# Eight small steps moved from VectorE to GpSimd, the first weights loaded and folded in three pieces, and a separate program for the last two groups

**Trace summary.** The page is one execution under the profiler, slowest core; times in us unless marked ns, Lnnn a source line. Parts: engine busy times, 40 slices in busy tenths (PEclk is TensorE's granted clock), DMA queues, the critical chain, the costliest instruction groups (busy, mean ns, idle before and its releaser), DMA issues. The chain is left out here.

```text
span 2789.7 us, 49914 instructions
## 1 busy us (share of the span) xinstructions
PE 2641.5 (95%) x14624; PEld 2173.9 (78%) x14688; DVE 2396.5 (86%) x5638; ACT 1750.7 (63%) x3688; POOL 2058.8 (74%) x2880
## 2 busy tenths in 40 slices
PE   5999999999999999999999999999999999999985
PEld 4778877878877878877878877878877878877873
DVE  4588889988889988889988889988889888889885
ACT  4566666666666666666666666666666666666653
POOL 3367787877787877787877777877777877777866
PEclk9999999999999999999999999999999999999998
DMA  3000000000000000000000000000000000000000
GB/s 135 8 9 12 5 8 11 11 11 11 4 8 11 11 11 11 4 8 11 11 11 11 0 11 11 11 11 11 0 11 11 11 11 9 2 11 11 8 5 8
DMA packets 28182, 34.23 MB, mean 12 GB/s; under 512 B 2672, under 2 KB 27248, under 8 KB 27440
## 3 DMA queue, kind: packets, MB, share of 16 engines
q1 hardware_dynamic: 28144, 33.77, 3.7%
HBM read 25.37 MB, written 8.39 MB: 12 GB/s over the span
## 5 line engine op out<-in xcount | busy, mean ns | idle before, releaser
L1104 DVE SCALAR_TENSOR_TENSOR acc<-bank,cw,acc 128x253 f32<-128x253 f32 x1920 | 770.4, 470 | 120.8 <-ACT acc L783 120.2
L1434 PE MATMUL bank<-hT,w_in 128*128 128x256 f32 x2560 | 607.5, 383 | 40.0 <-DVE acc L1104 39.2
L620 POOL TENSOR_TENSOR Em<-ee 128x1024 f32<-128x1024 f32 x256 | 562.0, 2215 | 64.9 <-DVE yv L1145 53.6
L1434 PEld LDWEIGHTS bank<-hT,w_in 128*128 128x128 f32 x2560 | 481.1, 191 | 156.7 <-DVE acc L1104 54.0
L1266 DVE SCALAR_TENSOR_TENSOR Em<-Em,p 128x1024 f32<-128x1024 f32 x256 | 429.6, 1678 | 1.7 <-POOL Em L620 1.7
L917 ACT ACTIVATE Em<-Em,rden 128x1024 f32<-128x1024 f32 x256 | 293.0, 1145 | 113.6 <-DVE Em L1275 113.5
L635 POOL TENSOR_TENSOR W<-W,Em 128x1024 f32<-128x1024 f32 x128 | 330.6, 2583 | 8.5 <-ACT Em L917 0.3
L783 ACT ACTIVATE acc<-bank,cb,cw 128x253 f32<-128x253 f32 x640 | 323.5, 559 | 0.0
L1275 DVE TENSOR_TENSOR Em<-Em,products 128x1024 f32<-128x1024 f32 x256 | 310.7, 1214 | 4.6
L1604 PE MATMUL products<-w_de,h2T 128*128 128x512 f32 x512 | 239.0, 610 | 44.2 <-DVE Em L1275 44.1
L1619 PE MATMUL bank<-h2T,w_up 128*128 128x256 f32 x1024 | 242.2, 379 | 1.4 <-ACT sim L887 0.7
(11 more groups left out here) (199 smaller groups left out, 5342.3 us busy)
## 6 DMA issues: line engine op xcount, KB each, us to landing
x_in<-x_dram SPq DMA_DIRECT2D x32, 256.0 KB, 2.7
x_res<-x_dram SPq DMA_DIRECT2D x32, 256.0 KB, 2.7
out_dram<-f SPq DMA_DIRECT2D x32, 256.0 KB, 2.2
w_in<-in_wT_dram SPq DMA_DIRECT2D x1, 3080.0 KB, 12.3
w_up<-upT_dram SPq DMA_DIRECT2D x1, 1024.0 KB, 15.1
w_de<-down_eT_dram SPq DMA_DIRECT2D x1, 1024.0 KB, 17.1
w_down<-downT_dram SPq DMA_DIRECT2D x1, 1024.0 KB, 19.1
w_ue<-up_e_dram SPq DMA_DIRECT2D x1, 1024.0 KB, 21.2
```

What stands on the lines that cost most here:

```text
L620: nc.gpsimd.tensor_tensor(Em[:, k], bc(ee[:, k, 0:XD], 2, KEYS), bc(ee[:, k, XD:XD + KEYS], 1, XD), ALU.mult).then_inc(E_done.sem, 1)
L1104: ins = V.scalar_tensor_tensor(acc[:, r, a, TAPS - 1:], ps[:, a * TOK + k:(a + 1) * TOK - TAPS + 1 + k], cw[:, t, k:k + 1], acc[:, r, a, T ...
L1434: last = mm(ring[j % 2][:, a * TOK:(a + 1) * TOK], w_in[:, k, at:at + P], hT[:, k, :], start=k == 0, stop=k == DK - 1)
```

**Timings so far.**

- median of three executions: 2789.25 us
- the profiled execution's own time: 2791.39 us
- its span in the trace: 2789.7 us
- TensorE matmul busy: 2641.5 us (95%)
- VectorE busy: 2396.5 us (86%)
- GpSimd busy: 2058.8 us (74%)
- ScalarE busy: 1750.7 us (63%)
- TensorE busy from 0 to 85 us: 52.34 of 85 us, clock 0.90
- TensorE busy from 1200 to 1284 us: 81.68 of 84 us, clock 1.00
- TensorE busy from 2720 to 2760 us: 21.08 of 40 us, clock 0.74
- VectorE busy from 2720 to 2760 us: 25.77 of 40 us
- GpSimd busy from 2720 to 2760 us: 30.53 of 40 us
- TensorE busy from 2760 to 2790 us: 16.53 of 30 us, clock 0.95

**Computes.**

```python
# mixer, on h = rmsnorm(layernorm(x)) * norm_w
z, xbc, dt = split(h @ in_proj_w.T)             # 512 | 2560 | 8 columns
xbc = silu(conv4(xbc) + conv_b); X, B, C = split(xbc)
y = chunked scan over 128 tokens (8 heads, state 128 x 64)
mix = rmsnorm((y + D_skip * X) * silu(z)) * gnorm_w @ out_proj_w.T
x1 = x + layernorm(layernorm(x) + mix)
# feed-forward, on t = layernorm(x1)
sx, sy = two searches of 64 keys in 4 heads     # t @ w_q.T against keys
best 8 of the pairs sx_i + sy_j in each head -> softmax -> p
w = silu((t . down_embed[expert]) * p)          # for the 8 chosen experts
f = sum of w * up_embed[expert] + silu(t @ W_up.T) @ W_down.T
out = x1 + layernorm(f)
```

**Change tried.**

1. The subtractions that prepare the exponentials (`ee`) move from VectorE (`ffn_best`) to GpSimd (`ffn_args`). GpSimd waits for the reciprocals `rden` before `mixer_scale`, and the table of head 0 of chunk 1 is filled after `mixer_root_y`, without its gate. VectorE masks heads 2 and 3 one after the other.
2. The input projection comes in three pieces (columns for X, for B, C and dt, for z), each folded when it is there. The product of query weights and keys is made in the first group, after z; `w_out` is folded after the convolutions of the first group.
3. The last two groups have a program of their own, `ending`. There the products for chunk 0 of the last group go to the two `ring` banks, and in three of the four last chunks TensorE sums the heads: eight matmuls of `Em` with the identity for each head, accumulated in PSUM, take the place of three additions on GpSimd and a transposition.

```diff
 # sync
-            sp.dma_start(hid[0:64, :, :], wq).then_inc(loaded_c, 16)
-            sp.dma_start(xbcT[0:64, 0:2, :], keysT).then_inc(loaded_c, 16)
-            sp.dma_start(w_in[:], in_wT).then_inc(loaded_in, 16)
+            at = INNER + 4 * TOK
+            sp.dma_start(w_in[:, :, INNER:at], in_wT[:, :, INNER:at]).then_inc(loaded_x, 16)
+            sp.dma_start(w_in[:, :, at:], in_wT[:, :, at:]).then_inc(loaded_bc, 16)
+            sp.dma_start(w_in[:, :, 0:INNER], in_wT[:, :, 0:INNER]).then_inc(loaded_z, 16)
...
 # gpsimd
+            def ffn_args(e, c):
+                pool.wait_ge(best_done.sem, best_done.at(e, c * RH + RH - 1))
+                if c == 0 and later(e):
+                    pool.wait_ge(E_done.sem, E_done.at(e - 1, CH * RH - 1))
+                rows = ee[:, c * RH:(c + 1) * RH]
+                nc.gpsimd.tensor_tensor(rows[:, :, XD:XD + KEYS], sim[:, c, 1], bc(s8[:, c, 1, :, 0], 2, KEYS),
+                                        ALU.subtract).then_inc(own_pool, own.one())
...
@@ do_group, gpsimd
                 if a:
                     mixer_cum(g)
                     mixer_parts(g)
+                if b:
+                    ffn_args(e, 0)
+                if a:
                     mixer_head(g)
+                if b:
+                    ffn_args(e, 1)
                 if n is not None:
                     mixer_norm(n)
                     mixer_halo(n)
+                if b:
+                    pool.wait_ge(rden_done.sem, rden_done.at(e))
                 if a:
                     mixer_scale(g, 0)
...
-                if b:
-                    weigh(e, 1, 0, gate=g)
                 if a:
                     mixer_root_y(g)
+                if b:
+                    weigh(e, 1, 0)
+                if a:
                     tail_root3(g)
...
+            def ending(e, f):
+                tail_root4(e)
+                weigh(f, 1, 1, 2, 3)
+                collect(f, 0, 2)
+                ffn_args(e, 0)
+                ffn_args(e, 1)
+                collect(f, 0, 3)
+                add_last(f, 1)
+                weigh(e, 0, 0, 1, 2, 3)
+                add_last(e, 0)
+                pool.wait_ge(WT_ps.sem, WT_ps.at(f, 3))
+                weigh(e, 1, 0, 1, summed=True)
+                ffn_root(f)
+                weigh(e, 1, 2, 3, summed=True)
+                add_last(e, 1)
+                ffn_root(e)
@@ vector
-            for k in range(DK):
-                last = V.tensor_scalar(w_in[:, k, :], w_in[:, k, :], nw[:, k:k + 1], None, ALU.mult)
+            def fold(loaded, first, last):
+                dve.wait_ge(loaded, 16)
+                for k in range(DK):
+                    V.tensor_scalar(w_in[:, k, first:last], w_in[:, k, first:last], nw[:, k:k + 1], None, ALU.mult)\
+                        .then_inc(folded, 1)
...
             mixer_stats(0)
+            fold(loaded_x, INNER, INNER + 4 * TOK)
+            fold(loaded_bc, INNER + 4 * TOK, PROJ)
             do_group(0, None, None, 1)
@@ do_group, vector
                     ffn_mask(e, 0, 2)
+                    ffn_mask(e, 0, 3)
+                if c:
+                    ffn_store(f)
+                if b:
                     ffn_times(e, 0, 2)
-                if c:
-                    ffn_store(f)
-                if b:
-                    ffn_mask(e, 0, 3)
                 if a:
                     tail_sum(g)
@@ vector
+            def ending(e, f):
+                ffn_last(f, 1)
+                ffn_mask(f, 1, 0)
+                tail_residual(e)
+                ffn_times(f, 1, 0)
+                for h in (1, 2):
+                    ffn_mask(f, 1, h)
+                    ffn_times(f, 1, h)
+                ffn_best(e, 0)
+                ffn_best(e, 1)
+                ffn_mask(f, 1, 3)
+                ffn_times(f, 1, 3)
+                ffn_choose(e)
+                ffn_last(e, 0, ring)
+                for h in range(RH):
+                    ffn_mask(e, 0, h)
+                    ffn_times(e, 0, h, ring)
+                ffn_stats(f)
+                ffn_last(e, 1)
+                ffn_mask(e, 1, 0)
+                ffn_times(e, 1, 0)
+                ffn_store(f)
+                for h in (1, 2, 3):
+                    ffn_mask(e, 1, h)
+                    ffn_times(e, 1, h)
+                ffn_stats(e)
+                ffn_store(e)
@@ tensor
-            do_group(None, NG - 1, NG - 2, None)
-            do_group(None, None, NG - 1, None)
+            def ffn_sum(e, c, before, added):
+                for q in range(2):
+                    pe.wait_ge(WT_sb.sem, WT_sb.at(*before[q]))
+                for h in range(RH):
+                    flat = Em[:, c * RH + h].rearrange("p a b -> p (a b)")
+                    pe.wait_ge(Zs_done.sem, Zs_done.at(e, c * RH + h))
+                    if h == 1:
+                        pe.wait_ge(last_added, added)
+                    for i in range(ET):
+                        last = mm(pairb[i // 4][:, i % 4 * P:(i % 4 + 1) * P], flat[:, i * P:(i + 1) * P], ident[:],
+                                  start=h == 0 and i % 4 == 0, stop=h == RH - 1 and i % 4 == 3)
+                        if h == RH - 1 and i % 4 == 3:
+                            last.then_inc(WT_ps.sem, 1)
...
+            def ending(e, f):
+                ffn_A(f, 1)
+                ffn_down(f, 0)
+                tail_h2T(e, None)
+                ffn_sim(e, 0)
+                ffn_sim(e, 1)
+                ffn_down(f, 1)
...
+                ffn_A(e, 0, [ring[0][:], ring[1][:]])
+                ffn_up(e, 0)
+                ffn_WT(f, 0, e)
+                ffn_out(f, 0)
+                for j in range(1, FT // 2):
+                    ffn_up(e, j)
+                pe.wait_ge(Z_done.sem, Z_done.at(f, CH * RH - 1))
+                ffn_A(e, 1, [fA[:, 0:512], fA[:, 512:]])
+                ffn_sum(f, 1, [(f, 0), (f, 1)], 1)
+                ffn_out(f, 1)
+                ffn_sum(e, 0, [(f, 2), (f, 3)], 2)
+                ffn_down(e, 0)
+                ffn_down(e, 1)
+                ffn_out(e, 0)
+                ffn_sum(e, 1, [(e, 0), (e, 1)], 3)
+                ffn_out(e, 1)
```

More of the change, by code:

```diff
@@ L377, in _ @@
             nc.gpsimd.tensor_copy(ident_b[:], ident[:]).then_inc(own_pool, own.one())
[L378 to L382, removed]
             pool.wait_ge(own_pool, own.n)
@@ L386, in _, with skip_weights @@
             own.restart()
+            pool.wait_ge(loaded_c, 16 * 6)
+            def skip_weights():
+                for i in range(INNER // P):
+                    nc.gpsimd.tensor_tensor(skip[:, 2 * i:2 * i + 2], ident[:].rearrange("p (h d) -> p h d", h=2),
+                                            bc(head_c[:, 2, 2 * i:2 * i + 2], 2, HD), ALU.mult).then_inc(skips, 1)
             def mixer_norm(g):
@@ L606, in tail_root4, with weigh @@
                 nc.gpsimd.tensor_tensor(shift4[:], rs4[:], neg_mean4[:], ALU.mult).then_inc(root4.sem, 1)
-            def weigh(e, c, *heads, gate=None):
-                if gate is not None:
-                    pool.wait_ge(y_done.sem, y_done.at(gate, CH - 1))
+            def ffn_args(e, c):
[5 more added lines that the diff above has]
+                                        ALU.subtract).then_inc(own_pool, own.one())
+                nc.gpsimd.tensor_tensor(rows[:, :, 0:XD], sim[:, c, 0, :, 0:XD], bc(s8[:, c, 0, :, 0], 2, XD),
+                                        ALU.subtract).then_inc(own_pool, own.one())
+                for s in range(2):
+                    at = XD + KEYS + s * TOP
+                    nc.gpsimd.tensor_tensor(rows[:, :, at:at + TOP], s8[:, c, s], bc(s8[:, c, s, :, 0], 2, TOP),
+                                            ALU.subtract).then_inc(own_pool, own.one())
+                pool.wait_ge(own_pool, own.n)
+                pool.sem_inc(earg_done.sem, 1)
+            def weigh(e, c, *heads, summed=False):
                 for h in heads:
@@ L617, in weigh @@
                         pool.wait_ge(rden_done.sem, rden_done.at(e))
-                    if later(e):
+                    if later(e) and not summed:
                         pool.wait_ge(W_part.sem, W_part.at(e - 1, c * (RH - 1) + max(h - 1, 0)))
@@ L689, in _ @@
             mixer_halo(0)
+            skip_weights()
             do_group(0, None, None, 1)
@@ L706, in _, with search_weights @@
             nc.scalar.mul(neg_a[:], neg_a[:], -1.0).then_inc(own_act, own.one())
-            for k in range(DK):
-                act.wait_ge(simw_ps, k + 1)
-                nc.scalar.activation(w_sim[:, k, :], ring[k][:, :], ACT.Copy).then_inc(own_act, own.one())
             act.wait_ge(own_act, own.n)
[L711 to L714, removed]
+            def search_weights():
+                act.wait_ge(simw_ps, DK)
+                nc.scalar.activation(w_sim[:].rearrange("p k n -> p (k n)"), fA[:], ACT.Copy).then_inc(simw_sb, 1)
             def mixer_norm(g, t):
@@ L900, in ffn_exp, with ffn_experts @@
```

(127 more changed lines are left out.)

30 lines of the change are left out of this document (21 added, 9 removed).

**Forecast.** TensorE was taken to bound the loop (busy 81.7 of 84 us), waits the start and end. Gains of 10, 20 and 20 us sum to 50; with a little kept back for the loop: 2743 us, range 2722 to 2768.

**Outcome.** New time over old: 0.974, so faster.

The changed kernel took 2717.23 us (median of four executions, the lowest 2714.9) against 2788.8 us of the kernel before on the same chip: a ratio of 0.974, 95% interval 0.9721 to 0.9759.

A forecast was written before the change was run, and what follows sets the result against it.

The forecast's parts named there:

- The start: Before the first convolution: it starts some 15 us earlier, query-key products cost perhaps 4 us in group 0; 10 us gained.
- The loop: Each of 29 steps: moved subtractions and earlier masks of heads 2 and 3 remove perhaps 0.7 us; 20 us gained.
- The risk that I named: Each of 29 steps: GpSimd delays the scan's decay by 2 us, 58 us, kernel 2817 us; chance of slower 0.04.
- The end: Last two groups: tables begin earlier, VectorE runs through without waiting, kernel ends near 2769 us; 20 us gained.
- The front of my chain: Last group: tables of exponentials, with nothing else queued ahead, begin near 2724 us instead of 2734.47.

The follow-up runs named there:

- the new orders: Kernel before with only the loop's mask, table, reciprocal-wait and x1 orders changed, subtractions still on VectorE: 2828.62 us, ratio 1.0132.

**Why the prediction was right in direction and too small.**

The forecast was 2743 us, 2722 at the least, made up of 10 us gained at the start, 20 in the loop and 20 at the end. Measured were 12 to 14 at the start, 64 in the loop, and a loss of 5 to 6 at the end against the end that was there before.

**The main cause.** The kernel became 72 us faster because TensorE, which sets the length of a loop step, lost the two waits on VectorE that each step had: 1.0 us before the last pair of the input projection and 0.7 us before the products with the experts. From 252 to 2600 us these waits came to 48.7 us before and to nothing after, and a step went from 83.67 to 81.54 us (30 steps between the same copy in both traces: 63.8 of the 75 us between the two profiled spans). As listed they account for 1.74 of the 2.13 us. Counted from the start of the block of matmuls ahead of a wait to the start of the block behind the waiting one, the first cost 1.31 us (4.77 instead of 3.46) and the second 0.89 (5.22 instead of 4.33 with the change), so they account for nearly all of it. With only the four small subtractions of each chunk moved from VectorE to GpSimd, the first wait was gone and the kernel took 2748.79 us, 39 us less; that is more than half of the gain, and it comes from these subtractions no longer standing on VectorE until a sum on GpSimd ended.

**The start: right, and under-sized.** I forecast 10 us: the first convolution 15 us earlier, less 4 us for the products of queries and keys that now stand in group 0. The new start alone, put into the kernel before, gave 14.2 us. The first convolution came 16.4 us earlier, and with the products, 3.78 us long, the first step became 2.9 us longer. TensorE's waits in it didn't shrink; about 1.1 us came back since 16 matmuls behind the products ran at a clock of 1.00, and at 0.67 before. In the changed kernel's own trace the start gave 11.9 us.

**The loop: one wait right, the other given nothing, the term three times too small.** I forecast 0.7 us per step, 20 us in all, and took it from the masks: the mask of head 2 would no longer run beside GpSimd's table. That held. The two masks now take 2.48 us together where one alone took 2.08 before, and the 0.7 us before the products are gone, which cost 0.89 us a step. The step that failed is that I gave nothing to the other wait, the 1.0 us before the convolution, which the moved subtractions end. With only these moved the kernel gained 39 us: one step took 82.35 us instead of 83.67, and the 0.7 us stayed as it was. I had the number in hand, four small subtractions that took 4.0 us beside GpSimd's sums and 0.75 us alone, with the convolution behind them that TensorE waits for, and I didn't carry it to that wait.

**The two halves aren't worth their sum one by one.** With only the new orders the kernel took 2828.62 us, 41 us more than before; on top of the subtractions the same orders gain about 24 us. (That is 2748.79 less the 14.2 us of the start, which leaves 2734.6, against 2710.29 with both halves, the start and the old end.) Alone, they remove the 0.7 us, but TensorE then comes earlier to a convolution that stands behind VectorE's small subtractions, and these stand behind GpSimd's sums. The wait grew to 2.0 us in 27 steps (53.9 us), and the granted clock after it was 0.65 for 3 us, so a step took 85.07 us.

**The risk that I named didn't come.** I held it possible that GpSimd, with the subtractions and a new wait for the reciprocals, would delay the scan by 2 us a step and cost 58 us. TensorE's waits for ScalarE's decay and transposed B are 6.7 and 7.0 us from 252 to 2600 us, in the kernel before 6.1 and 7.0. GpSimd had the room: from 1200 to 1284 us it was busy 64.3 of 84 us before and 68.2 after.

**The end: wrong.** I forecast 20 us gained there. With the old end put back the changed kernel took 2710.29 us instead of 2716.08, and 170.9 us instead of 175.8 from the 32nd copy of dt to the end: the new end loses 5 to 6 us. The front of my chain held: the last group's tables begin 28.2 us after its residual instead of 37.9 (2652.47 after 2624.28; 2734.47 after 2696.57). Two things ate it. First, the residual itself now stands behind the products of the group before, which run at reduced clock (eight matmuls in 5.39 us, 3.60 at full clock); it starts 6.5 to 7 us later than with the old end (2624.28 against 2617.04, the 32nd copy of dt being 0.7 us apart). With that step alone moved forward, the last stretch was 3.2 us shorter. Second, I counted eight matmuls in place of one addition of GpSimd, and left out that there are 192 of them in all, 7.31 us for each of three chunks, on an engine that has everything else of the two groups to do. TensorE was busy 53.27 of the 55 us from 2652 to 2707 and became what sets the end. With half of these matmuls left out the last stretch was 4.5 us shorter (5.5 counted from the first of them), and then the norm of the group before took over: TensorE waited 2.76 us for it. These two runs name two parts of the loss and not their exact shares, as the parts overlap.

**What to carry to other kernels.**

When the busiest engine waits a little in every step, list each of its waits, and go from each back along the engine that ends it until an instruction is longer than elsewhere in the same trace; that excess is what moving work can give. A small VectorE instruction between SBUF tiles that stood beside a long GpSimd one cost here what was left of the long one (2.38 us for 32 elements), so it is the first to move, and a reordering that only speeds up the waiting engine can lose until it has moved. In a tail, add up the work that a new program puts on each engine between the last full step and the end before crediting it with a shorter chain: an engine that idled 17 us for its data can be full once it is given the sums.

**What the runs showed of the hardware.**

- Three subtractions of 64, 32 and 32 elements per partition took 3.7 us on VectorE beside two GpSimd sums (1.27, 0.18 and 2.38 us; the short one fell between the sums), and 0.50 us with GpSimd idle; the convolutions, which read PSUM for one of their inputs, took 2.42 us for six in either case. On GpSimd the four subtractions of a chunk took 1.36 us in all (0.62, 0.30 and 0.44).
- A wait of 1.05 us left TensorE's clock at 1.00 in the stretch that followed; after one of 1.99 us in the loop it was 0.65 for 3 us. A quarter of a microsecond more waiting per step (2.0 against 1.0 and 0.7) thus made the step 1.4 us longer. Not each wait of that length did so: in the kernel with the new start alone, one of 1.99 us ahead of 39.51 us was followed by a clock of 1.00.
- A matmul of a 128x128 block of float32 with the identity, accumulated in PSUM, took 0.114 us at full clock in a row of 64 (7.31 us); GpSimd's addition of the same 1024 elements took 2.35 us and eight such matmuls 0.91.
